# The last image of a self-attention in a step order of its own, and a new order at the experts' head with matmuls on zeros

**Profiler page.** The page is one execution under the profiler, slowest core; times in us unless marked ns, Lnnn a source line. Parts: engine busy times, 40 slices in busy tenths (PEclk is TensorE's granted clock), DMA queues, the critical chain, the costliest instruction groups (busy, mean ns, idle before and its releaser), DMA issues. The chain is left out here.

```text
span 2086.9 us, 27696 instructions
## 1 busy us (share of the span) xinstructions
PE 1992.0 (95%) x10080; PEld 1387.0 (66%) x10080; DVE 1417.0 (68%) x2111; ACT 1283.0 (61%) x2205; POOL 254.2 (12%) x278
## 2 busy tenths in 40 slices
PE   5999999999999999999999998999999969999997
PEld 4787888854554544545445446888888748888886
DVE  6676676667777777777777756777777535566655
ACT  4344444447777777777777766777777545566554
POOL 2000000021222222122222100000000000000000
PEclk8999999989999999999999999999999989999999
DMA  3234648883565554554445321222221164433441
GB/s 116 89 100 136 213 144 229 252 228 69 110 118 112 121 115 109 107 122 107 107 107 122 110 64 58 86 84 79 82 81 61 51 225 154 152 141 142 152 152 51
DMA packets 136791, 253.43 MB, mean 121 GB/s; under 512 B 23376, under 2 KB 87632, under 8 KB 132688
## 3 DMA queue, kind: packets, MB, share of 16 engines
q1 hardware_dynamic: 128848, 226.45, 39.6%
q0 software_dynamic: 7680, 25.17, 3.5%
q10 hardware_dynamic: 128, 0.03, 0.0%
HBM read 143.81 MB, written 107.24 MB: 120 GB/s over the span
## 5 line engine op out<-in xcount | busy, mean ns | idle before, releaser
L849 DVE TENSOR_REDUCE a_nmax<-a_sm 128x1 f32<-128x1024 f32 x512 | 603.2, 1219 | 186.5 <-PE a_sm L869 186.1
L1136 ACT ACTIVATE p_shared<-a_st 128x512 f32<-128x512 f32 x1024 | 556.7, 597 | 239.5 <-PE a_st L1164 238.4
L1179 PE MATMUL a_pv<-p_shared,a_va 128*32 128x512 f32 x2048 | 272.5, 604 | 0.0
L1164 PE MATMUL a_st<-a_qf,a_kf 121*128 121x512 f32 x704 | 252.4, 437 | 4.6 <-PEq L1203 2.3
L1164 PEld LDWEIGHTS a_st<-a_qf,a_kf 121*128 121x128 f32 x704 | 119.0, 188 | 196.7 <-ACT p_shared L1136 185.7
L869 PE MATMUL a_sm<-a_kf,a_qf 120*128 120x512 f32 x704 | 204.0, 407 | 1.9 <-PEq L249 1.8
L2191 DVE SCALAR_TENSOR_TENSOR x_h_lo<-x_hid,x_wts,x_h_hi 128x512 fp32r<-128x512 f32 x128 | 95.8, 750 | 140.1 <-ACT x_h_hi L2152 140.0
L2281 PE MATMUL x_h_ps<-x_v_hi,x_w 128*128 128x512 f32 x512 | 183.8, 401 | 0.0
L2295 PE MATMUL x_y_ps<-x_h_hi,x_w 128*128 128x512 f32 x512 | 181.3, 396 | 0.0
L2148 ACT ACTIVATE x_hid<-x_h_ps,x_bias 128x512 f32<-128x512 f32 x128 | 88.2, 689 | 139.7 <-PE x_h_ps L2281 139.5
L869 PEld LDWEIGHTS a_sm<-a_kf,a_qf 120*128 120x128 f32 x704 | 131.7, 193 | 38.7 <-DVE a_mrow L862 5.6
(11 more groups left out here) (309 smaller groups left out, 3381.0 us busy)
## 6 DMA issues: line engine op xcount, KB each, us to landing
x_w<-w_d SPq DMA_DIRECT2D x31, 1024.0 KB, 9.0
rel_d<-p_shared SPq DMA_DIRECT2D x12, 2048.0 KB, 11.5
a_qf<-rel_d SPq DMA_DIRECT2D x22, 512.0 KB
a_qf<-rel_d SPq DMA_DIRECT2D x44, 256.0 KB
c_xtok<-in_x SPq DMA_DIRECT2D x8, 1024.0 KB, 6.5
va_d<-c_va SPq DMA_DIRECT2D x16, 512.0 KB, 7.0
a_va<-va_d SPq DMA_DIRECT2D x32, 256.0 KB, 16.3
a_w_st<-in_L_ffn_W POOLq DMA_DIRECT2D x32, 256.0 KB, 4.5
```

The lines of the kernel that those rows point to most:

```text
L849: nc.vector.tensor_reduce(nmax[:, h, t:t + 1], sm[k % 2][:], axis=AX.X, op=ALU.max, negate=True).then_inc(sm_read, 1)
L1136: nc.scalar.activation(probs[:, t % 2, h, half * HALF:(half + 1) * HALF], st[half][:], ACT.Exp).then_inc(exp_done, 1)
L1164: nc.tensor.matmul(st[half][:], kf[j][0:ROW_M + 1, h, t * P:(t + 1) * P], qf[j][0:ROW_M + 1, h, 2 * t // TT, half * HALF:(half + 1) * HALF ...
L1179: m = nc.tensor.matmul(pv[32 * h:32 * h + 32, cols], va[j][:, t, h, :], probs[:, t % 2, h, cols], start=t == 0, stop=t == TT - 1, skip_gro ...
```

**Timings so far.**

- median of 3 runs: 2088.24 us (2087.3 to 2092.81)
- the profiled execution: its time, its span: 2088.64 us, 2086.9 us
- TensorE busy (share of the span): 1992.0 us (95%)
- VectorE, ScalarE, GpSimd busy: 1417.0 us (68%), 1283.0 us (61%), 254.2 us (12%)
- first scores of the last image: 1627.92 us
- last scores of the last image: 1663.40 us
- last transpose of the last image: 1685.27 us
- first hidden product, first expert product: 1699.30 us, 1706.70 us

**Computes.**

```python
# self-attention, for each image (1024 tokens, 256 channels, 128 units)
Q, K, V = inputs @ W_q, inputs @ W_k, inputs @ W_v
w = softmax(Q @ K.T * scale)
t = t + ((w @ V) @ W_o + b_o + inputs)

# experts, on x = layer_norm(t)
logits = jnp.mean(x, axis=1) @ Wr + br
routing_weights = softmax(logits)
expected_loads = routing_weights.sum(axis=0) * (N / B)
scale = jnp.where(expected_loads > capacity, capacity / expected_loads, 1.0)
routing_weights = softmax(routing_weights * scale)
top_w, top_i = jax.lax.top_k(rw_tok, 2)
top_w = softmax(top_w)
h = gelu(x @ W1[e] + b1[e])
y = h @ W2[e] + b2[e]
out = layer_norm(sum(top_w * y) + x, gamma, beta)
t = t + out
```

**Modification.** In the self-attention the last image gets a list of its own (LAST), which takes in the tail list. Its shared PSUM tile c_ps is used in the same order as for the other images, so output 3 is ahead of transpose 2. The statistics of pairs ("vpair") are cut in two steps, "vvar_of" (statistics) and "vapply_of" (scaling).

The hunks in which only the third argument of c_at goes away are left out below.

At the experts' head the third softmax stands ahead of the first image's split in high and low part. The split is made by halves of the tokens and no more by chunks of channels, and the first hidden product waits for one half. The first four weight transfers are issued ahead of the bias. TensorE runs 2, 3, 10 and 4 matmuls on a tile of zeros in between, into a PSUM tile that is written anew later.

```diff
--- before.py
+++ after.py
@@ -1618,8 +1618,7 @@
         NCS = len(C_STEPS)
-        C_LAST = C_STEPS[:5] + [("turn", 2), ("out", 3), ("turn", 3)]
-        c_at = lambda what, t, n: (C_LAST if n == B - 1 else C_STEPS).index((what, t))
+        c_at = lambda what, t: C_STEPS.index((what, t))
         BETWEEN = [
@@ -1632,15 +1631,24 @@
 
-        TAIL = [("out", 2), ("probs", 7), ("turn", 0), ("vpair", 2), ("half", 3), ("turn", 1), ("values", 3), ("turn", 2),
-                ("out", 3), ("vpair", 3), ("turn", 3)]
+        LAST = [
+            [("out", 2, -1), ("probs", 7, -1), ("vt", 1, 0), ("turn", 0, -1)],
+            [("probs", 0, 0), ("half", 3, -1), ("turn", 1, -1)],
+            [("values", 3, -1), ("grow", 0, 0), ("probs", 1, 0)],
+            [("grow", 1, 0), ("out", 3, -1), ("vvar", 1, -1), ("probs", 2, 0), ("half", 0, 0), ("grow", 2, 0), ("grow", 3, 0)],
+            [("probs", 3, 0), ("vapply", 1, -1), ("values", 0, 0), ("turn", 2, -1), ("res", 0, 0)],
+            [("probs", 4, 0), ("half", 1, 0), ("turn", 3, -1), ("grow", 4, 0)],
+            [("grow", 5, 0), ("probs", 5, 0), ("values", 1, 0), ("out", 0, 0)],
+            [("grow", 6, 0), ("out", 1, 0), ("vvar", 0, 0), ("grow", 7, 0), ("half", 2, 0), ("res", 1, 0), ("probs", 6, 0), ("values", 2, 0),
+             ("probs", 7, 0), ("vapply", 0, 0), ("out", 2, 0), ("half", 3, 0), ("turn", 0, 0), ("values", 3, 0), ("vvar_of", 2, 0), ("turn", 1, 0),
+             ("vapply_of", 2, 0), ("out", 3, 0), ("turn", 2, 0), ("vvar_of", 3, 0), ("vapply_of", 3, 0), ("turn", 3, 0)]]
 
...
                 steps.append(("scores", i, b, s))
-                steps += [(what, k, b + d, s if d == 0 else 1 - s) for what, k, d in BETWEEN[i]
+                steps += [(what, k, b + d, s if d == 0 else 1 - s) for what, k, d in (BETWEEN if after else LAST)[i]
                           if (d == 0 and (b or what != "vt")) or (d == 1 and after) or (d == -1 and before)]
@@ -1651,7 +1659,6 @@
                 run(period(b, b % 2, True, b + 1 < B))
-            run([(what, k, B - 1, 1) for what, k in TAIL])
 
...
@@ -1717,7 +1724,7 @@
                             nc.gpsimd.tensor_tensor(rstdt[:, k], vart[:, k], power[:], ALU.pow).then_inc(rstdt_ready, 1)
-                        if what == "vpair":
+                        if what == "vvar_of":
                             pool.wait_ge(vart_ready, n * 2 + k)
...
@@ -1818,10 +1825,9 @@
                             first.normalize(dve, n, k)
-                        elif what == "vpair":
+                        elif what == "vvar_of":
 
                             q = pair(k % 2)
-                            dve.wait_ge(c_done, n * NCS + c_at("turn", k % 2, n) + 1)
                             dve.drain()
@@ -1830,6 +1836,9 @@
                             nc.vector.tensor_scalar(vart[:, 1, q], mvt[:, q, 1], 1e-5, None, ALU.add).then_inc(vart_ready, 1)
+                        elif what == "vapply_of":
+                            q = pair(k % 2)
+                            dve.wait_ge(c_done, n * NCS + c_at("turn", k % 2) + 1)
                             dve.wait_ge(rstdt_ready, n * 2 + k)
...
@@ -2034,7 +2043,7 @@
                         steps.append((what, 1 - j, n, q))
-                if k >= UNITS - 4 and k < UNITS - 4 + KC and after:
+                if k >= UNITS - 4 and k < UNITS - 2 and after:
                     steps.append(("split", k - UNITS + 4, b + 1, 1 - s))
@@ -2069,11 +2078,11 @@
                             sp.wait_ge(y_done, n * UNITS - UNITS + HB)
-                        sp.dma_start(bias[s][:, k], bias_d[e]).then_inc(small_loaded[s][k], 16)
                         if first and k == 0:
...
                                 sp.dma_start(bits(w[s][:, k, 0:2, :, tile(f)]), w_d[e, :, 0:2, :, tile(f)]).then_inc(first_loaded[f], 16)
-                        else:
+                        sp.dma_start(bias[s][:, k], bias_d[e]).then_inc(small_loaded[s][k], 16)
+                        if not first or k:
                             sp.dma_start(bits(w[s][:, k, 0:2]), w_d[e, :, 0:2]).then_inc(w_loaded[s][2 * k], 16)
@@ -2124,6 +2133,7 @@
 
+                nc.gpsimd.memset(bits(h_lo[HB - 1][:]), 0.0).then_inc(consts, 1)
                 nc.gpsimd.memset(power[:], -0.5)
@@ -2136,7 +2146,7 @@
                                 act.wait_ge(y_done, n * UNITS - UNITS + HB)
-                            nc.scalar.activation(v_hi[s][:, k], vT[s][:, k], ACT.Copy).then_inc(vhi_ready, 1)
+                            nc.scalar.activation(v_hi[s][:, :, half(k)], vT[s][:, :, half(k)], ACT.Copy).then_inc(vhi_ready, 1)
                         if what == "hidden":
@@ -2159,10 +2169,9 @@
                 for i, (probs, in_) in enumerate(((rw, lg[:]), (rw, lg[:]), (wrow, best[:, 0:TOPK]))):
-                    if i == 2:
-                        run([("split", c, 0, 0) for c in range(KC)])
                     act.wait_ge(max_ready, i + 1)
                     nc.scalar.activation(probs[:], in_, ACT.Exp, bias=nmax[:], accum_out=total[:]).then_inc(exp_ready, 1)
+                run([("split", j, 0, 0) for j in range(2)])
                 nc.scalar.preload_act_table_set("gelu_and_others")
@@ -2180,9 +2189,10 @@
                         if what == "split":
-                            dve.wait_ge(vhi_ready, n * KC + k + 1)
-                            nc.vector.tensor_tensor(v_lo[s][:, k], vT[s][:, k], bits(v_hi[s][:, k]), ALU.subtract).then_inc(v_split, 1)
-                            if k == KC - 1 and n:
+                            dve.wait_ge(vhi_ready, n * 2 + k + 1)
+                            nc.vector.tensor_tensor(v_lo[s][:, :, half(k)], vT[s][:, :, half(k)], bits(v_hi[s][:, :, half(k)]), ALU.subtract
+                                                    ).then_inc(v_split, 1)
+                            if k == 1 and n:
                                 weigh_bias(n, s)
@@ -2249,13 +2259,13 @@
                 nc.vector.max_index(idx[:], best[:], rw[:]).then_inc(chosen, 1)
-                run([("split", c, 0, 0) for c in range(KC)])
                 softmax(wrow[:], best[:, 0:TOPK], 2)
-                dve.wait_ge(consts, 1)
+                dve.wait_ge(consts, 2)
                 dve.drain()
...
                                         ).then_inc(factor_ready, 1)
+                run([("split", j, 0, 0) for j in range(2)])
                 dve.wait_ge(product_done, 3)
@@ -2268,8 +2278,8 @@
                             j, e, f = unit(k)
-                            if k == 0:
-                                pe.wait_ge(v_split, n * KC + KC)
+                            if e == f == 0:
+                                pe.wait_ge(v_split, n * 2 + j + 1)
                             if n == j == e == 0:
@@ -2308,17 +2318,26 @@
                 pe.sem_inc(out_ready, 1)
+                def warm(count):
+                    for _ in range(count):
+                        nc.tensor.matmul(y_ps[1][1][:], h_lo[HB - 1][:, 0:P], h_lo[HB - 1][:], start=True, stop=True)
+
+                pe.wait_ge(consts, 1)
+                warm(2)
                 pe.wait_ge(router_loaded, 32)
...
                 m.then_inc(product_done, 1)
+                warm(3)
                 pe.wait_ge(factor_ready, 2)
...
                 nc.tensor.matmul(loads, ones[:, 0:B], rw[:], start=True, stop=True).then_inc(product_done, 1)
-                pe.wait_ge(consts, 1)
+                warm(10)
+                pe.wait_ge(consts, 2)
                 pe.wait_ge(factor_ready, 3)
                 nc.tensor.matmul(spread, ones[:], diag[:].rearrange("b c k -> b (c k)"), start=True, stop=True).then_inc(product_done, 1)
+                warm(4)
                 all_images(pe, run)
```

More of the change, by code:

```diff
@@ L1661, in load_x @@
                 def load_x(n, j):
-                    sp.wait_ge(c_read, (n - 2) * NCS + c_at("out", 2 * j + 1, n - 2) + 2)
+                    sp.wait_ge(c_read, (n - 2) * NCS + c_at("out", 2 * j + 1) + 2)
                     sp.nop(nofuse=True)
@@ L1666, in store_t @@
                 def store_t(n, j):
-                    sp.wait_ge(c_read, n * NCS + c_at("out", 2 * j + 1, n) + 2)
+                    sp.wait_ge(c_read, n * NCS + c_at("out", 2 * j + 1) + 2)
                     sp.nop(nofuse=True)
@@ L1671, in store_v @@
                 def store_v(n, j):
-                    sp.wait_ge(c_read, n * NCS + c_at("turn", 2 * j + 1, n) + 2)
+                    sp.wait_ge(c_read, n * NCS + c_at("turn", 2 * j + 1) + 2)
                     sp.nop(nofuse=True)
@@ L1776, in run @@
                         elif what == "turn":
-                            act.wait_ge(c_done, n * NCS + c_at("turn", k, n) + 1)
+                            act.wait_ge(c_done, n * NCS + c_at("turn", k) + 1)
                             if k % 2 == 0:
@@ L1857, in run @@
                         elif what == "out":
-                            dve.wait_ge(c_done, n * NCS + c_at("out", k, n) + 1)
+                            dve.wait_ge(c_done, n * NCS + c_at("out", k) + 1)
```

(4 more changed lines are left out.)

**Outcome.** About level: a run takes 0.36% less time than it did.

The median after the change is 2082.26 us (9 runs), of the kernel before 2089.18 us (9 runs). The ratio is 0.9964, 95% interval 0.995 to 0.9978: 7.5 us less, 4.6 to 10.4 by the interval. In per cent that is 0.36 less (0.22 to 0.50).

What follows compares the result with a forecast made beforehand. It took TensorE's in-order work and a chain of latencies at the last image's end as the bound. Self-attention saves 4 us, the head about 0: 2088.2 - 4 = 2084.2 us, range 2080.8 to 2087.4.

Steps and rivals of the forecast that it cites:

- the new wait that it feared: Last image, seventh step: output 0 right behind values 1 makes a new wait; no size given.
- The rival with a better head: Experts' head: if the second bias lands as much earlier as TensorE is ready, up to 2.5 us sooner, 2081.5 us.
- Output 3 ahead of transpose 2: Last image's tail: output product ahead of the transpose takes out 2.6 us of wait; chunk 1's transpose copy gives about 0.8 back.
- The last chain stays: Last image's end: the 3.92 us wait stays nearly whole, since statistics, power and scaling still follow the output product.
- A last transpose at full clock, 0.5 us: Last image's end: a shorter wait keeps the clock up, so the last transpose may take 0.6 instead of 1.11 us.
- only one wait of 1.53 us between the score tiles: Last image: spreading the statistics should save the 1.53 us that scores once waited for maximum and exponential.
- The head gives about nothing: Experts' head: zeros delay the router about 0.5 us; VectorE still waits for the second bias, so about 0 gained.
- the strongest way to slower: ScalarE holds TensorE over 4 us in the seventh step and zeros push the router chain over a microsecond: 2089.5 us.

**Why the prediction was right, and where its steps missed.**

**The main cause: in the new order of its steps the last image of the self-attention takes 57.35 - 51.18 = 6.17 us less.** With the new order of the last image alone the kernel took 2082.32 us (ratio 0.9967, interval 0.995 to 0.9984), as much as the whole change took off (0.9964, 0.995 to 0.9978). With the new experts' head alone it took 2087.63 us (ratio 1.0001, 0.9982 to 1.0019).

**The number: in the range, the saving nearly twice the forecast.** The prediction was 2084.2 us, 4 us less, all of it from the self-attention and none from the head. It had the direction and the place, and the 2082.26 us lies in its range (2080.8 to 2087.4). The saving was 7.5 us by the ratio, where the range ended at 7.4. It gave 0.72 to a change within 0.3% and 0.25 to more; measured is 0.36%, by the interval 0.22 to 0.50, so the less likely case is what came out. Its terms don't quite add up either: 2.6 for the wait ahead of output 3, less 0.8, 0.5 for the last transpose and 1.5 for the wait between the score tiles make 3.8, and the new wait that it feared, for which it gave no number, would make it less than that and not 4. The rival with a better head, 2.5 us sooner, is 2081.7 and not 2081.5.

**Output 3 ahead of transpose 2: right.** Output products and transposes share one PSUM tile, so output 3 had to wait until transpose 2 was copied out. The exchange was put at 2.6 us less 0.8 for the copy of transpose 1. The wait ahead of output 3 went from 2.59 to 1.02 us, so 1.57 us. In the old tail, where transpose 1 stands ahead of the values' product 3, this wait is 0.47 us after the exchange, and the exchange alone took 2.52 us off the last image. So standing right behind transpose 1 has a real price, 0.55 us of wait.

**The last chain stays: right.** From output 3 to the last transpose it was 5.03 us and is 5.09. Statistics, power and scaling have to follow the product.

**A last transpose at full clock, 0.5 us: wrong.** It took 1.12 us against 1.11. TensorE had idled 1.06 and 2.31 us with one transpose between, and the clock in this stretch was 0.50.

**The sum behind the last scores: right in part by luck.** The terms 1.8 and 0.5 make 2.3 us, and this stretch shrank by 2.23 us, from 21.87 to 19.64. But the 0.5 did not come. In its place smaller waits that the prediction had not named went away: 0.47 and 0.42 us ahead of output 2 and transpose 0 have become one of 0.25, and the long last wait, 3.92 us, is 1.06 and 2.31 us around transpose 2.

**The step that missed: only one wait of 1.53 us between the score tiles, and a new one in the seventh step.** This stretch shrank by 3.94 us, from 35.48 to 31.54, where the prediction had at most 1.5. The wait of 1.53 us did go: on VectorE the maximum of the fourth score tile had stood behind the statistics of the image before (it started at 1645.32 us), and now stands ahead of them. The prediction let output 0 wait for the values' product 1, which stands right ahead of it. But output k reads the values' product k, and that of output 0 was done two score tiles earlier; output 0 in fact starts at once. The prediction also left the smaller waits out (0.18, 0.23 and 0.73; 2.67 us in all with the 1.53). TensorE's idle time between first and last scores fell by 2.65 us, to 0.02. Its busy time there fell by 1.29 us, mainly since output 1 moved behind the last scores. The stretch behind shrank all the same, although it took this work in. Over both stretches up to the end of the last transpose the idle time went from 10.16 (58.48 - 48.32) to 4.67 us (52.31 - 47.64). That is 5.49 of the 6.17 us; the other 0.68 us is busy time, and it was not traced to single matmuls.

**The parts add up to most of it.** The order between the score tiles with the old tail gave 2.59 us in the trace (3.95 in front, 1.36 given back behind), the exchange in the old tail 2.52; the whole order gives 6.17. The last 1.06 us come only with the whole list. Its trace shows two waits less than that of the new order with the old tail: output 2 no longer waits 0.47 us, nor transpose 0 1.25 us, as other matmuls stand in front of each. Whether cutting the statistics in two helped was not tried, and 1.06 us is little more than the 0.92 us by which the last image of one and the same code differed between two profiles (57.35 and 58.27). In the times the two parts are less clear: ratio 0.9984 (0.9968 to 1.0001) for the exchange, 0.9997 (0.9986 to 1.0008) for the score tiles.

**The head gives about nothing: right in the time, and by the reason that was given and one more.** The prediction put the router product 0.5 us later by the first two matmuls on zeros and their memset. It starts 1.87 us behind the first router operation against 0.90, so 0.97 us later, and the indices of the experts come 6.42 us behind that operation against 5.31. The weights, which were to start 0.5 us earlier, start 7.47 us behind it against 6.91, and the second bias is issued 0.7 us later. The clock was full in the hidden products (1.00 against 0.66), and still the first expert product started 19.70 us after that operation against 18.56. What ends last there is data: the second expert's bias landed at 18.33 us and the product's own weights at 18.19. With the bias issued earlier it was weighed 4.0 us sooner, yet the product started at 18.16 us, 0.05 us after its weights had landed. Without the zeros the hidden products ran at half clock at first, and TensorE still waited 1.00 us for the data; the kernel took 2080.45 us (ratio 0.9963, interval 0.9945 to 0.9981), as fast as with them. Of the strongest way to slower, the push of the router chain by over a microsecond came true and ScalarE holding TensorE in the seventh step did not.

**What the head costs stays open within limits.** In the profile of the whole change it is 2.7 us longer up to the second expert product, in that of the head alone 0.9. Four profiles with the old head spread from 23.62 to 25.38 us, and two of the new gave 27.03 and 25.26. The times of the kernel with the new head alone allow 3.8 us less to 4.0 more. In the longest case TensorE stood still twice, 1.21 and 1.86 us; behind that the granted clock was 0.63 and then 0.52, and twelve matmuls took 4.6 instead of about 3.1 us. With the head alone it stood still 0.93 and 1.91 us, and the clock stayed at 1.00; what made the difference is not shown. The two stages of that one profile net 6.17 - 2.70 = 3.47 us less, which is less than the interval of the time (4.6 to 10.4) allows. So a typical execution of the whole change probably has a shorter head than this one; that was not measured.

**The times are coarser than the traces.** In eight profiles the last image's first scores started between 1619.00 and 1633.29 us, though everything ahead of them is the same code. A part of 2 to 3 us is seen in distances within the stage and hardly in the time.

**What to carry to other kernels.**

Where an engine works through a fixed list, look up for each step which product it really reads: a step that uses a result of two rounds ago can stand anywhere, and work that is moved behind the last round can fill waits that the tail has anyway. Matmuls on zeros kept the clock up here (1.00 against 0.66) and bought nothing, since TensorE was not what ended last; ask first when the weights and the smallest transfer behind them land, and whether the zeros stand ahead of the operation whose result sends for these weights. For parts of 2 us in 2,000 count between two landmarks of one stage and not by the whole time, and take the same distance from several profiles of the same code first: here it varied by 0.9 us in the last image and by 1.8 us in the head.

**What the runs showed of the hardware that was not expected.**

Here a small transfer behind a large one landed with the large one. The 3 KB bias issued ahead of all weights landed after 1.6 us, behind four transfers of 256 KB after 4.1 us, and behind another megabyte, issued 1.14 us after it, after 6.9 us, 0.14 us later than that megabyte. The second bias landed 0.13 to 0.25 us after that megabyte in each of the seven profiles where it was issued behind it (landings are read to 0.1 us); issued ahead of it, behind the four of 256 KB, it took 3.4 us. The Trainium skill, in "DMA: Bandwidth & Descriptors", section "Queues, rings and completion order", says that a transfer's semaphore increment is a strongly ordered write, which lands only after every earlier write of the same DMA engine. The traces agree: 0.13 to 0.25 us behind. Transfers that are simply served one after the other would show the same, and no run here tells the two apart.
